# The attention loop of TensorE written as whole periods, with the token transposes inside one

## The chip, the cores and the metric

The kernel runs on one core of a Trainium2 chip. Its time is the device time of one execution in microseconds (us). Of the kernel before there are three runs: 4271.65 us median, 4270.77 lowest, 4278.08 highest. A core has five engines with programs of their own: TensorE (PE, matrix products and transposes through the identity), VectorE (DVE), ScalarE (ACT), GpSimd (POOL) and SyncE (SP, which issues DMAs). They meet only at semaphores.

## The reference

The input x is 8 batches of 512 tokens with 128 features, all float32. The result is x + attention(layernorm(x)) + layers(layernorm(x)).

```python
xn = _layernorm(x)
# attention: 16 heads of 64, over all 512 tokens of a batch
qn = q / max(|q|, EPS);  kn = k / max(|k|, EPS)
attn = softmax(qn @ kn.T * exp(min(logit_scale, MAX_LOG_SCALE)))
out = (attn @ v) @ w_out + b_out
# layers: DEPTH = 6 times
x = attn_layer(shift_tokens(x), ...) + x      # local attention in windows of 32
x = ffn_layer(shift_tokens(x), ...) + x
```

The change touches the first of the two branches alone, the attention over 512 tokens, which the kernel computes first.

## The kernel before, in words

The attention works in periods. A period is one pair of heads of one batch: 8 pairs (`PAIRS`) times 8 batches are 64 pairs, numbered n = 0 to 63, and `a` is the pair within its batch. The work is pipelined over the periods: while the scores of pair n are computed, the queries, keys and values of pair n + 2 are projected, those of n + 1 are transposed, the weights of n - 1 are multiplied with its values, and pair n - 2 goes through the output projection. So the periods run from -2 to 65.

TensorE runs in a period, in this order: scores 0 (`scores`, L1049), the projection of queries and keys (L1084) and of values (L1091), scores 1; then the transposes of queries and keys (L1111), the transposes of the reciprocal denominators (L1120), the output projection (L1127, into bank `ps_w`), scores 2, the first half of the weights times values (`values_times`, L1060), scores 3 and the second half. The first part is the function `project_pair`, from the transposes on it is `attend_pair`. A product in float32 is two passes on the chip, so a matmul of the program is two records of a trace, and two weight loads.

The others follow. ScalarE takes the exponentials (L664) and copies the transposed queries and keys out of PSUM (L690, L692; semaphores `a_qT`, `a_kT`). VectorE takes the smallest score (L812), transposes the exponentials in blocks (L820), scales the product (L830), adds the output projection to the sums (L849, semaphore `a_acc`), and holds some of the norms. GpSimd does the norms and SyncE the copies of the values through DRAM.

Once in a batch, in the period a = 5, the normalized tokens of the next batch are transposed on TensorE into `ps_w` (`transpose_tokens`, L1037), and ScalarE copies them to `xnT` (`copy_tokens`, L656, semaphore `a_xtsb`). They are first needed by the projection of the next period. This is called the token period here. The bank is also that of the output projection, which follows in the same period.

The order is written out by hand for each engine. TensorE's program is a loop over 7 batches around a loop of four passes; a pass is two periods, cut between `project_pair` and `attend_pair`. Ahead of it stand the periods -2 to 4 and the first part of 5, behind it the rest of 61 and up to 65, written out with constant numbers. In the loops the numbers to wait for are computed in registers. The columns of the output weights in `woA` are stored rotated by three pairs, so that the loop's own counter addresses them.

The later part of the kernel, the six layers, has a loop over the batches of a layer (L341) in a loop over pairs of layers (L349), which the change leaves alone.

Of the kernel before, what the change touches and what calls it, by code (L numbers as in the profile page):

```python
# [12 lines left out]
P = 128  # L13
# [7 lines left out]
DIM = 128  # L21
H, DH = 16, 64
PAIRS = H // 2
# [25 lines left out]
class Turn:  # L49
# [38 lines left out]
def build(nc, x_in, consts, a_logit, a_bout, a_wqk, a_wv, a_wo, l_wqk, l_wv, l_wo, l_scale, l_w1, l_w2, l_small, out, xd, accd, vd):  # L88
# [8 lines left out]
    with ExitStack() as ctx:  # L97
# [544 lines left out]
        def _(act):  # L642
# [25 lines left out]
            def attend(b, first, last):  # L668
                for a, i, has in periods(b, first, last):
                    if has(-1):  # L670
                        exponentials(a - 1, i - 1, 3)
                    if has(2):
                        n = i + 2
                        past(act, a_tk, n - 1)
                        for half, src in enumerate((ps_q, ps_k)):
                            act.wait_ge(a_p, n * 2 + half + 1)
                            act.activation(qkA[:, a % 2, 2 * half:2 * half + 2].rearrange("p u c -> p (u c)"), src,
                                           ACT.Copy).then_inc(a_qk, 1)
                    if has(0):
                        exponentials(a, i, 0)  # L680
                    if has(2):
                        n = i + 2
                        act.wait_ge(a_v, n + 1)
                        past(act, a_vd[a % 2], (b * (PAIRS // 2) + a // 2 + 1) * 16)
                        act.activation(vA[:, a % 2].rearrange("p k d -> p (k d)"), ps_v, ACT.Copy).then_inc(a_vsb, 1)
                    if a == 5 and not last:
                        copy_tokens(b + 1)
                    if has(1):
                        act.wait_ge(a_tq, i + 2)
                        act.activation(qTA[:, (a + 1) % 2], ps_q, ACT.Copy).then_inc(a_qT, 1)  # L690
                        act.wait_ge(a_tk, i + 2)
                        act.activation(kTA[:, (a + 1) % 2], ps_k, ACT.Copy).then_inc(a_kT, 1)  # L692
                    if has(-1):
                        n = i - 1
                        act.wait_ge(a_rb, n + 1)
                        past(act, a_ysb, n)
                        act.activation(rB, ps_v, ACT.Copy).then_inc(a_rB, 1)
                    if has(0):
                        exponentials(a, i, 1)
                        exponentials(a, i, 2)  # L700
# [302 lines left out]
        def _(pe):  # L1003
# [30 lines left out]
            def transpose_tokens(b):  # L1034
                pe.wait_ge(a_xn, b + 1)
                for u in range(NU):
                    t = nc.tensor.transpose(ps_w[:, u * P:(u + 1) * P], xnn[:, u * P:(u + 1) * P], ident)  # L1037
                t.then_inc(a_xt, 1)
# [22 lines left out]
                                                 start=(k == 0), stop=(k == SEQ // WIN - 1), skip_group_check=True)  # L1061
                return m

            def has(n0, d):

                return n0 is None or 0 <= n0 + d < NB * PAIRS

            def project_pair(m2, e, c, n0=None):

                i = m2 * 2 + e
                if has(n0, 0):
                    scores(e, i, 0)
                if has(n0, 2):
                    n = i + 2
                    if n0 == -2:
                        pe.wait_ge(a_xtsb, 1)
                    past(pe, a_ysb, i - 1)
                    if not has(n0, 0):  # L1080
# [12 lines left out]
                    m.then_inc(a_v, 1)  # L1093
                if has(n0, 0):
                    scores(e, i, 1)

            def attend_pair(m2, e, c, n0=None):

                i = m2 * 2 + e
                if has(n0, 1):
                    n = i + 1
                    pe.wait_ge(a_kn, n + 1)
                    for part, src, done in ((0, ps_q, a_tq), (1, ps_k, a_tk)):
                        if has(n0, 2):
# [6 lines left out]
                if has(n0, -1):  # L1113
                    pe.wait_ge(a_rx, i)
                    if has(n0, 2):
# [6 lines left out]
                if has(n0, -2):  # L1122
                    pe.wait_ge(a_ysb, i - 1)
                    if has(n0, 1):
                        pe.wait_ge(a_qT, i + 2)
                    for u in range(NU):
                        m = nc.tensor.matmul(ps_w[:, u * P:(u + 1) * P], oTA[:, e, u * P:(u + 1) * P],  # L1127
                                             woA[:, bass.ds(c * DIM, DIM)], start=True, stop=True)
                    m.then_inc(a_o, 1)
                if has(n0, 0):  # L1130
                    scores(e, i, 2)
                if has(n0, -1):
                    pe.wait_ge(a_rB, i)
                    if has(n0, 1):
# [6 lines left out]
                if has(n0, 0):  # L1141
                    scores(e, i, 3)
                if has(n0, -1):
                    values_times(1 - e, 1).then_inc(a_y, 1)

            def attend_all():

                first, last = 5, (NB - 1) * PAIRS + 5
                for n in range(-2, first + 1):
                    project_pair(n // 2, n % 2, (n + 2) % PAIRS, n)  # L1150
                    if n < first:
                        attend_pair(n // 2, n % 2, (n - first) % PAIRS, n)
                with pe.Fori(0, NB - 1) as b:
                    transpose_tokens(b + 1)
                    with pe.Fori(0, PAIRS // 2) as k:
                        m2 = b * (PAIRS // 2) + k + 2
                        attend_pair(m2, 1, k * 2)
                        project_pair(m2 + 1, 0, k * 2)
                        attend_pair(m2 + 1, 0, k * 2 + 1)
                        project_pair(m2 + 1, 1, k * 2 + 1)  # L1160
                for n in range(last, NB * PAIRS + 2):
                    attend_pair(n // 2, n % 2, (n - first) % PAIRS, n)
                    if n < NB * PAIRS + 1:
                        project_pair((n + 1) // 2, (n + 1) % 2, (n + 3) % PAIRS, n + 1)

            transpose_tokens(0)
            attend_all()
# [242 lines left out]
```

## Time and profile before

| | us |
|---|---|
| profiled execution, its own time | 4271.65 |
| its span, first to last instruction | 4269.8 |
| PE busy | 3947.7 (92%) |
| DVE busy | 3894.2 (91%) |
| ACT busy | 2606.0 (61%) |
| POOL busy | 2663.1 (62%) |

The span and the execution's time differ by 1.85 us, which lie around the first and the last instruction. The attention fills the first 1000 us or so (the periods end at about 1000 us), the layers the rest. Over the span 145 packets of 2.38 MB on the DMA queue q8 and 85 packets of 0.70 MB on q14 carry instructions. "Idle before" in brackets is the time the engine waited ahead of a row and what released it; "issue" means that the profile shows nothing that it waited for.

### The profile page before, as it was taken

What the parts mean: (1) busy time and instruction counts of PE and PEld (TensorE: products, weight loads), DVE (VectorE), ACT (ScalarE), POOL (GpSimd) and SP (SyncE); (2) the same over time, 40 slices, a digit from 0 to 9 for tenths busy, and PEclk for the clock granted to TensorE, in tenths of its full rate; (3) what the DMA queues carried; (4) which work ended last, traced back from release to release, by engine and by line L of the source; (5) the groups of instructions that cost most, each with busy time, mean ns of one, the idle gap of its engine ahead of it and who ended that gap; (6) DMA issues with size and microseconds to landing.
All of it is one profiled execution on the core that took longest, in us unless ns stands there. A gap on an engine that the chain in (4) does not pass through costs nothing. (4 is left out here: it accounts for less than half of the span.)

```text
span 4269.8 us, 124751 instructions
## 1 busy us (share of the span) xinstructions
PE 3947.7 (92%) x48616; PEld 2740.7 (64%) x48616; DVE 3894.2 (91%) x4863; ACT 2606.0 (61%) x3780; POOL 2663.1 (62%) x4596
## 2 busy tenths in 40 slices
PE   5999999997899999999999999999999999999996
PEld 3666666664666666666666666666666666666664
DVE  5888888886999999999999999999999999999994
ACT  3556666663566666666666666666666666666663
POOL 3555555553666666667667676666766667667673
PEclk9999999998999999999999999999999999999999
DMA  4445545442000011000110001100011000010000
GB/s 112 90 91 97 97 91 99 96 90 58 22 17 16 17 29 30 16 17 17 30 29 16 17 16 30 29 17 17 17 29 30 16 17 16 20 38 16 18 16 14
DMA packets 342438, 165.06 MB, mean 39 GB/s; under 512 B 114240, under 2 KB 337472, under 8 KB 341184
## 3 DMA queue, kind: packets, MB, share of 16 engines
q1 hardware_dynamic: 342208, 161.99, 17.1%
q8 instruction: 145, 2.38, 0.2%
q14 instruction: 85, 0.70, 0.1%
HBM read 115.67 MB, written 33.69 MB: 35 GB/s over the span
## 5 line engine op out<-in xcount | busy, mean ns | idle before, releaser
L616 POOL TENSOR_TENSOR pn<-es,rden 128x1024 f32<-128x1024 f32 x192 | 366.7, 1910 | 691.9 <-DVE rden L940 691.9
L707 ACT ACTIVATE y<-ps 128x1024 f32<-128x1024 f32 x384 | 372.3, 1021 | 506.8 <-PE ps L1175 506.7
L620 POOL TENSOR_TENSOR t<-t 128x1024 f32<-128x1024 f32 x192 | 454.7, 2368 | 88.1 <-DVE t L892 88.1
L664 ACT ACTIVATE t<-ps,amx 128x512 f32<-128x512 f32 x512 | 347.9, 689 | 241.3 <-DVE amx L812 241.3
L892 DVE TENSOR_TENSOR t<-ps,tabl 128x512 f32<-128x512 f32 x768 | 490.8, 681 | 0.0
L890 DVE TENSOR_TENSOR t<-ps,tabl 128x1024 f32<-128x1024 f32 x384 | 467.0, 1216 | 18.9 <-ACT sq L723 13.3
L622 POOL TENSOR_TENSOR t<-t 128x1024 f32<-128x1024 f32 x192 | 452.8, 2358 | 4.8 <-DVE t L892 4.8
L994 DVE TENSOR_TENSOR qn<-t,rn 128x2048 f32<-128x2048 f32 x192 | 438.1, 2282 | 4.9 <-POOL rn L398 4.9
L950 DVE TENSOR_REDUCE ss<-sq 128x32 f32<-128x2048 f32 x192 | 436.9, 2275 | 0.0
L1024 PEld LDWEIGHTS ps<-cst,qn 128*128 128x128 f32 x3072 | 350.9, 142 | 117.0 <-issue 60.7
L812 DVE TENSOR_REDUCE amx<-ps 128x2 f32<-128x1024 f32 x256 | 311.0, 1215 | 120.9 <-PE ps L1049 120.8
L1236 PE MATMUL ps<-acc,y 128*128 128x128 f32 x3072 | 368.3, 279 | 36.6 <-ACT qT L727 32.3
L1236 PE MATMUL ps<-wm,y 128*128 128x128 f32 x3072 | 365.7, 277 | 33.8 <-ACT qT L727 33.8
L1236 PEld LDWEIGHTS ps<-acc,y 128*128 128x128 f32 x3072 | 353.1, 193 | 57.5 <-issue 57.4
L1236 PEld LDWEIGHTS ps<-wm,y 128*128 128x128 f32 x3072 | 350.2, 192 | 53.9 <-issue 53.9
L1024 PE MATMUL ps<-cst,qn 128*128 128x128 f32 x3072 | 371.8, 275 | 14.0 <-DVE qn L994 10.3
L1289 PE MATMUL ps<-kpad,qT 128*32 128x128 f32 x12288 | 383.9, 278 | 0.0
L1289 PEld LDWEIGHTS ps<-kpad,qT 128*32 128x32 f32 x12288 | 331.0, 111 | 45.5 <-issue 44.4
L1018 PE MATMUL ps<-wm,xT 128*128 128x512 f32 x768 | 357.8, 609 | 0.9 <-ACT xT L750 0.7
L1018 PE MATMUL ps<-acc,xT 128*128 128x512 f32 x768 | 355.2, 605 | 0.0
L820 DVE STREAM_TRANSPOSE kpad<-t 128x1024 f32<-128x1024 f32 x256 | 315.4, 1232 | 0.0
L1049 PE MATMUL ps<-qk 64*128 64x512 f32 x1024 | 290.0, 644 | 4.3 <-ACT t L664 3.5
(135 smaller groups left out, 8213.1 us busy)
## 6 DMA issues: line engine op xcount, KB each, us to landing
y<-values_dram SPq DMA_DIRECT2D x128, 256.0 KB, 5.1
wm<-values_dram SPq DMA_DIRECT2D x128, 256.0 KB, 4.9
values_dram<-qT SPq DMA_DIRECT2D x64, 256.0 KB, 2.3
tokens_dram<-x SPq DMA_DIRECT2D x96, 128.0 KB
xs<-tokens_dram SPq DMA_DIRECT2D x192, 64.0 KB, 1.8
xw<-tokens_dram SPq DMA_DIRECT2D x192, 64.0 KB, 1.9
xsh<-x SPq DMA_DIRECT2D x48, 128.0 KB
xsh<-x SPq DMA_DIRECT2D x48, 127.0 KB
```

Source lines behind the costliest of these rows:

```text
L616: nc.gpsimd.tensor_tensor(heads(pn[:], H), heads(es[:], H), rden[:].unsqueeze(2).to_broadcast([P, H, KEYS]), ALU.mult).then_inc(l_p, 1)
L620: nc.gpsimd.tensor_tensor(t1[:, 0:INNER], t1[:, 0:INNER], t2[:, 0:INNER], ALU.add).then_inc(l_rotq, 1)
L622: nc.gpsimd.tensor_tensor(t1[:, INNER:2 * INNER], t1[:, INNER:2 * INNER], t2[:, INNER:2 * INNER], ALU.add).then_inc(l_rotk, 1)
L707: return act.activation(y[:].rearrange("p h (w q) -> p w h q", w=NW)[:, 2 * half:2 * half + 2], src.rearrange("p (w h q) -> p w h q", w=2, ...
L890: nc.vector.tensor_tensor(t13, q3, tabl[:, 0, u, i].unsqueeze(1).to_broadcast([P, H, DH]), ALU.mult)
L892: sine = nc.vector.tensor_tensor(t23[:, :, lo:lo + DH // 2], q3[:, :, hi:hi + DH // 2], tabl[:, 1, u, i, lo:lo + DH // 2].unsqueeze(1).to_ ...
L950: nc.vector.tensor_reduce(ss[:], heads(sq[:], 2 * H), X, ALU.add).then_inc(l_ss, 1)
L994: nc.vector.tensor_tensor(heads(qn[:], 2 * H), heads(t1, 2 * H), rn[:].unsqueeze(2).to_broadcast([P, 2 * H, DH]), ALU.mult).then_inc(l_qn, 1)
L1018: m = nc.tensor.matmul(pool[:, s * 512:(s + 1) * 512], src, wqkL[v][:, i * INNER + s * 512:i * INNER + (s + 1) * 512], start=True, stop=True)
L1024: t = nc.tensor.transpose(pool[:, a * P:(a + 1) * P], src[:, i * INNER + a * P:i * INNER + (a + 1) * P], ident)
L1236: m = nc.tensor.matmul(ps_o, y[:, h], mhL[s.v][:, slot(h)], start=(h == 0), stop=(h == H - 1))
L1289: m = nc.tensor.matmul(pool1[w * WIN:(w + 1) * WIN, a * 2 * KEYS:(a + 1) * 2 * KEYS], qT[:, a, w * WIN:(w + 1) * WIN], kpad[:, 2 * a:2 * a ...
```

## The change

TensorE's periods are written as one function `period`, and the loops are cut between periods rather than inside one. The periods -2 to 5 stand ahead of the loop. The loop over batches runs 6 times; its body is a loop of three passes over two periods (a = 6, 7, 0, 1, 2, 3), and then two more periods written out (a = 4, 5). The periods 54 to 65 stand behind it. The transposes of the tokens, which stood ahead of the transposes of queries and keys in the token period, now stand behind them, and wait for `a_acc`; the output projection of that period waits for `a_xtsb`. The output projection no longer waits for `a_qT` in any period. On ScalarE the copy of the tokens follows the copies of queries and keys. The output weights are stored rotated by four pairs.

```diff
@@ ScalarE
-                    if a == 5 and not last:
-                        copy_tokens(b + 1)
                     if has(1):
                         act.wait_ge(a_tq, i + 2)
                         act.activation(qTA[:, (a + 1) % 2], ps_q, ACT.Copy).then_inc(a_qT, 1)
                         act.wait_ge(a_tk, i + 2)
                         act.activation(kTA[:, (a + 1) % 2], ps_k, ACT.Copy).then_inc(a_kT, 1)
+                    if a == 5 and not last:
+                        copy_tokens(b + 1)
@@ TensorE, after the transposes of queries and keys
+                if tokens is not None:
+                    past(pe, a_acc, i - 2)
+                    transpose_tokens(tokens)
...
                 if has(-2):
                     pe.wait_ge(a_ysb, i - 1)
-                    if has(n0, 1):
-                        pe.wait_ge(a_qT, i + 2)
+                    if tokens is not None:
+                        pe.wait_ge(a_xtsb, tokens + 1)
                     for u in range(NU):
...
-                first, last = 5, (NB - 1) * PAIRS + 5
-                for n in range(-2, first + 1):
-                    project_pair(n // 2, n % 2, (n + 2) % PAIRS, n)
-                    if n < first:
-                        attend_pair(n // 2, n % 2, (n - first) % PAIRS, n)
-                with pe.Fori(0, NB - 1) as b:
-                    transpose_tokens(b + 1)
-                    with pe.Fori(0, PAIRS // 2) as k:
-                        m2 = b * (PAIRS // 2) + k + 2
-                        attend_pair(m2, 1, k * 2)
-                        project_pair(m2 + 1, 0, k * 2)
-                        attend_pair(m2 + 1, 0, k * 2 + 1)
-                        project_pair(m2 + 1, 1, k * 2 + 1)
-                for n in range(last, NB * PAIRS + 2):
-                    attend_pair(n // 2, n % 2, (n - first) % PAIRS, n)
-                    if n < NB * PAIRS + 1:
-                        project_pair((n + 1) // 2, (n + 1) % 2, (n + 3) % PAIRS, n + 1)
+                periods_of(-2, 8)
+                with pe.Fori(0, NB - 2) as b:
+                    with pe.Fori(0, 3) as k:
+                        for e in range(2):
+                            period(b * (PAIRS // 2) + k + 3, e, k * 2 + e)
+                    for e in range(2):
+                        period(b * (PAIRS // 2) + 6, e, 6 + e, None, b + 2 if e else None)
+                periods_of((NB - 1) * PAIRS - 2, PAIRS + 4)
```

The instructions of the other engines, ScalarE's copy of the tokens apart, are the same and in the same order. Three places of the programs follow.

TensorE before, the middle of an ordinary period of the inner loop, from the transposes of the denominators (L1120) to the first half of the values (L1060); a wait that hangs on a register's value stands at an instruction of its own:

```order
L1116 REGISTER_ALU [waits a_rx]
L1120 MATMUL ps<-cst,pT 128x128 [waits a_vsb]
L1120 MATMUL ps<-cst,pT 128x128 x3
L1127 ISA [waits a_qT,a_ysb]
L1127 MATMUL ps<-wo,es 128x128 x4
```

TensorE in the change, the same place:

```order
L1113 REGISTER_ALU [waits a_rx]
L1117 MATMUL ps<-cst,pT 128x128 [waits a_vsb]
L1117 MATMUL ps<-cst,pT 128x128 x3
L1124 REGISTER_ALU [waits a_ysb]
L1124 MATMUL ps<-wo,es 128x128 x4
```

Only the wait for `a_qT` is gone. In the token period of the change, the last of the loop's body, it reads as follows, with the transposes of the tokens at L1037:

```order
L1105 MATMUL ps<-cst,qn 128x128 x3
L1035 REGISTER_ALU [waits a_acc]
L1037 MATMUL ps<-cst,pn 128x128 [waits a_xn]
L1037 MATMUL ps<-cst,pn 128x128 x3
L1113 REGISTER_ALU [waits a_rx]
L1117 MATMUL ps<-cst,pT 128x128 [waits a_vsb]
L1117 MATMUL ps<-cst,pT 128x128 x3
L1124 MATMUL ps<-wo,es 128x128 [waits a_xtsb,a_ysb]
L1124 MATMUL ps<-wo,es 128x128 x3
```

On ScalarE in the token period (L656 is the copy of the tokens) the difference is this:

```order
+L688 ACTIVATE qk<-ps 128x512 [waits a_tq]
+L690 ACTIVATE qk<-ps 128x512 [waits a_tk]
 L656 ACTIVATE xnT<-ps 128x512 [waits a_xt]
-L690 ACTIVATE qk<-ps 128x512 [waits a_tq]
-L692 ACTIVATE qk<-ps 128x512 [waits a_tk]
 L697 ACTIVATE pn<-ps 128x512 [waits a_ysb,a_rb]
```

The copy has moved behind the two copies of queries and keys. Before, both loops of TensorE jump back at one place, behind scores 1, with two periods between the start of the inner loop and that place (1306 instructions when each matmul is counted as two passes of a load and a product, and the registers' instructions are added; 1326 from the start of the outer one). In the change the inner loop has 1305, and the outer loop jumps back over four periods, 2621 instructions.

## Rows read from the trace of the kernel before

**Rows 1.** Timeline, output projections of PE: start us, duration us, instruction.

```profile
256.59 1.15 PE L1127 MATMUL ps<-wo,es 128*128 x8
...
270.73 1.15 PE L1127 MATMUL ps<-wo,es 128*128 x8
...
372.70 1.15 PE L1127 MATMUL ps<-wo,es 128*128 x8
```

**Rows 2.** Timeline of all engines, one ordinary period of the loop.

```profile
581.94 0.65 DVE L830 TENSOR_TENSOR es<-ps,pn 128x512 f32<-128x512 f32 x1
...
582.74 1.99 PE L1084 MATMUL ps<-wm,xnT 128*128 x8 [0.25 <-DVE es L830]
...
586.61 1.09 PE L1111 MATMUL ps<-cst,qn 128*128 128x128 f32 x8
...
587.30 0.60 ACT L690 ACTIVATE qk<-ps 128x512 f32<-128x512 f32 x1
...
587.54 0.60 PE L1120 MATMUL ps<-cst,pT 128*128 128x128 f32 x4
...
587.80 0.59 ACT L692 ACTIVATE qk<-ps 128x512 f32<-128x512 f32 x1
...
588.17 1.15 PE L1127 MATMUL ps<-wo,es 128*128 x8
...
589.36 0.69 DVE L849 TENSOR_TENSOR acc<-acc,ps 128x512 f32 x1 [0.26 <-PE ps L1127]
```

**Rows 3.** Timeline, a token period in the loop.

```profile
602.80 0.65 PE L1037 MATMUL ps<-cst,pn 128*128 128x128 f32 x4
...
603.49 0.60 ACT L656 ACTIVATE xnT<-ps 128x512 f32<-128x512 f32 x1
...
604.83 1.15 PE L1127 MATMUL ps<-wo,es 128*128 x8
```

**Rows 4.** Timeline of PE, code ahead of the loop, and the loop's first pass.

```profile
91.39 1.13 PE L1127 MATMUL ps<-wo,es 128*128 128x128 f32 x8
...
105.27 1.13 PE L1127 MATMUL ps<-wo,es 128*128 128x128 f32 x8
...
111.07 0.65 PE L1060 MATMUL ps<-kpad,y 32*64 32x128 f32 x19 [1.75 <-issue]
...
121.48 1.13 PE L1127 MATMUL ps<-wo,es 128*128 128x128 f32 x8
...
137.91 1.15 PE L1127 MATMUL ps<-wo,es 128*128 x8
...
168.77 1.15 PE L1127 MATMUL ps<-wo,es 128*128 x8
```

**Rows 5.** DMA queues that carry instructions, 60 to 250 us: packets, MB, share.

```profile
q8 instruction: 15, 0.25, 0.5%
q14 instruction: 9, 0.07, 0.2%
```

**Rows 6.** The same queues, 260 to 930 us; q8 has no row there.

```profile
q14 instruction: 6, 0.05, 0.0%
```

**Rows 7.** Timeline of PE, first turn of a layer; the second half includes L349's jump back.

```profile
2116.19 3.70 PE L1018 MATMUL ps<-wm,xT 128*128 128x512 f32 x8
...
2133.39 3.70 PE L1018 MATMUL ps<-wm,xT 128*128 128x512 f32 x8
...
2648.80 3.70 PE L1018 MATMUL ps<-acc,xT 128*128 128x512 f32 x8
...
2653.94 0.76 PE L1024 MATMUL ps<-cst,qn 128*128 128x128 f32 x5 [1.44 <-issue]
...
2656.95 2.61 PE L1024 MATMUL ps<-cst,qn 128*128 128x128 f32 x11 [2.25 <-issue]
...
2670.74 3.70 PE L1018 MATMUL ps<-acc,xT 128*128 128x512 f32 x8
```

**Rows 8.** Busy time by stretch: us, PE, PEld, DVE, ACT, POOL, PEclk, DMA share, GB/s.

```profile
2656.00:2660.00 4.00, 3.05 (x14) 2.98 (x15) 0.84 (x3) 2.03 (x3) 2.53 (x2) 0.51 0.74 250
```

More of the change, by code:

```diff
@@ L1062, in values_times, with period, has @@
                 return m
-            def has(n0, d):
-                return n0 is None or 0 <= n0 + d < NB * PAIRS
-            def project_pair(m2, e, c, n0=None):
+            def period(m2, e, c, n0=None, tokens=None):
                 i = m2 * 2 + e
-                if has(n0, 0):
+                def has(d):
+                    return n0 is None or 0 <= n0 + d < NB * PAIRS
+                if has(0):
                     scores(e, i, 0)
-                if has(n0, 2):
+                if has(2):
                     n = i + 2
@@ L1079, in project_pair @@
                     past(pe, a_ysb, i - 1)
-                    if not has(n0, 0):
+                    if not has(0):
                         past(pe, a_qk, n * 2)
@@ L1093, in project_pair @@
                     m.then_inc(a_v, 1)
-                if has(n0, 0):
+                if has(0):
                     scores(e, i, 1)
-            def attend_pair(m2, e, c, n0=None):
-                i = m2 * 2 + e
-                if has(n0, 1):
+                if has(1):
                     n = i + 1
@@ L1105, in attend_pair @@
                     for part, src, done in ((0, ps_q, a_tq), (1, ps_k, a_tk)):
-                        if has(n0, 2):
+                        if has(2):
                             pe.wait_ge(a_qk, (n + 1) * 2 + part + 1)
@@ L1112, in attend_pair @@
                         m.then_inc(done, 1)
-                if has(n0, -1):
+                if tokens is not None:
+                    past(pe, a_acc, i - 2)
+                    transpose_tokens(tokens)
+                if has(-1):
                     pe.wait_ge(a_rx, i)
-                    if has(n0, 2):
+                    if has(2):
                         pe.wait_ge(a_vsb, i + 3)
@@ L1121, in attend_pair @@
                     m.then_inc(a_rb, 1)
-                if has(n0, -2):
+                if has(-2):
                     pe.wait_ge(a_ysb, i - 1)
-                    if has(n0, 1):
-                        pe.wait_ge(a_qT, i + 2)
+                    if tokens is not None:
+                        pe.wait_ge(a_xtsb, tokens + 1)
                     for u in range(NU):
@@ L1129, in attend_pair @@
                     m.then_inc(a_o, 1)
-                if has(n0, 0):
+                if has(0):
                     scores(e, i, 2)
-                if has(n0, -1):
+                if has(-1):
                     pe.wait_ge(a_rB, i)
-                    if has(n0, 1):
+                    if has(1):
                         pe.wait_ge(a_qT, i + 2)
@@ L1140, in attend_pair, with periods_of @@
                     values_times(1 - e, 0)
-                if has(n0, 0):
+                if has(0):
                     scores(e, i, 3)
-                if has(n0, -1):
+                if has(-1):
                     values_times(1 - e, 1).then_inc(a_y, 1)
+            def periods_of(first, count):
+                for n in range(first, first + count):
+                    b, a = n // PAIRS, n % PAIRS
+                    period(n // 2, n % 2, (a + 2) % PAIRS, n, b + 1 if a == 5 and n >= 0 and b + 1 < NB else None)
             def attend_all():
-                first, last = 5, (NB - 1) * PAIRS + 5
-                for n in range(-2, first + 1):
-                    project_pair(n // 2, n % 2, (n + 2) % PAIRS, n)
-                    if n < first:
-                        attend_pair(n // 2, n % 2, (n - first) % PAIRS, n)
-                with pe.Fori(0, NB - 1) as b:
-                    transpose_tokens(b + 1)
-                    with pe.Fori(0, PAIRS // 2) as k:
-                        m2 = b * (PAIRS // 2) + k + 2
-                        attend_pair(m2, 1, k * 2)
-                        project_pair(m2 + 1, 0, k * 2)
-                        attend_pair(m2 + 1, 0, k * 2 + 1)
-                        project_pair(m2 + 1, 1, k * 2 + 1)
-                for n in range(last, NB * PAIRS + 2):
-                    attend_pair(n // 2, n % 2, (n - first) % PAIRS, n)
-                    if n < NB * PAIRS + 1:
-                        project_pair((n + 1) // 2, (n + 1) % 2, (n + 3) % PAIRS, n + 1)
+                periods_of(-2, 8)
[6 more added lines that the diff above has]
+                periods_of((NB - 1) * PAIRS - 2, PAIRS + 4)
             transpose_tokens(0)
@@ L1390 @@
         "a_wv": wqkv_a[:, 2 * INNER:],
-        "a_wo": np.roll(pairs_of_heads(get["L0_attn_w_out"]).reshape(P, PAIRS, DIM), -3, 1).reshape(P, -1),
+        "a_wo": np.roll(pairs_of_heads(get["L0_attn_w_out"]).reshape(P, PAIRS, DIM), PAIRS // 2, 1).reshape(P, -1),
         "l_wqk": wqkv[:, :, 0:2 * INNER],
```

## The prediction

> **What bounds the kernel now.** I read the timeline of TensorE over the attention first, for the length of a period; then the timeline of all engines over one period, for the chain that closes it; then the timeline over code that runs for the first time; and last the DMA queues that carry instructions. The layers are not touched, so only the first 1000 us can change.
>
> The output projections mark the periods. In the loop an ordinary one takes 270.73 - 256.59 = 14.14 us, and the eight of a batch 372.70 - 256.59 = 116.11 us [rows 1]. One period closes as a chain through two engines [rows 2]: VectorE's scaling L830 starts at 581.94, TensorE's projection L1084 has waited 0.25 us for it and starts at 582.74; TensorE then runs without a gap to the transposes (586.61, 587.54) and the output projection (588.17), and VectorE's sum L849 waits 0.26 us for that, from where VectorE is busy until the next L830. So what starts the output projection earlier, or later, moves the whole period, up to about 0.26 us. GpSimd, SyncE and ScalarE have time to spare, except where TensorE waits for one copy.
>
> **The wait that goes.** The output projection waits for `a_qT`, ScalarE's copy L690. That copy ends at 587.30 + 0.60 = 587.90, and the projection starts 0.27 us later, at 588.17. Without the wait it could follow the four transposes L1120. Eight transposes take 587.54 - 586.61 = 0.93 us, so four take 0.47, and the start would be 588.01: 0.16 us earlier [rows 2]. `a_ysb`, which stays, was given long before (L830 at 581.94). The next thing late is again L849, which has 0.26 us of idle time to give, so the gain passes through. Of the 48 periods that stay in loops 42 are not token periods: 42 x 0.16 = -6.7 us. The bounds are 0 (something else of the register work stands there) and 0.26 (all that L849 can move), which is also the difference to code with constant numbers, 105.27 - 91.39 = 13.88 us [rows 4]: 0 to -10.9 us. Periods 54 to 60 leave the loop for such code: 7 x (13.88 - 14.14) = -1.8 us, apart from the fetching of it, below.
>
> **The token period.** Before, the tokens come first: L1037 at 602.80, the copy L656 at 603.49, and the output projection at 604.83, 2.03 us after the first transpose [rows 3]. In the change ScalarE copies queries and keys first. Counted from the first transpose, the second of these copies ends after (587.80 + 0.59) - 586.61 = 1.78 us [rows 2]; the tokens' copy follows with 0.60 [rows 3], and the output projection starts some 0.15 us later (estimated as half of the 0.27 above, since this wait sits on the matmul itself): 2.53 us, 0.50 more than before. L849 follows directly, so nothing hides it. Seven times: +3.5 us. The bounds are 0 (hidden) and 0.9 us (1.78 + 0.60 + 0.27 = 2.65 is 0.62, and some for `rB`, ScalarE's next copy): 0 to +6.3. The 0.5 us of TensorE for the transposes is paid before and after alike, and the new `a_acc` wait is for a sum two periods old: nothing.
>
> **The code that must be fetched again.** This is the large term. Code that runs for the first time is slower. Two periods with constant numbers took 121.48 - 91.39 = 30.09 us, where two at 13.88 make 27.76: 2.33 us lost, and the trace has TensorE idle for 1.75 us within a run of L1060, waiting for nothing it shows [rows 4]. The first two periods of the loop took 168.77 - 137.91 = 30.86 us against 2 x 14.14 = 28.28: 2.58 us. That is 1.2 us a period. Later passes lose nothing [rows 1]. The queues fit this: q8 brings 15 packets, 0.25 MB, while the code up to the end of the loop is first run [rows 5], and none from 260 to 930 us, while the loops repeat [rows 6]. So two periods (1326 instructions) stay in the engine. Code larger than what it holds comes again each time: the jump back over two layers brings both idle gaps of rows 7.
>
> The new outer loop jumps back over four periods, 2621 instructions. At 0.25 MB for the some 4100 instructions up to the end of the loop before, about 60 bytes each (an estimate from rows 5 and the counts of the program), that is 0.16 MB, ten packets, twice the loop that is known to stay. That TensorE starved although it was given packets only as it went [rows 4, 5] speaks for a store that is small and filled little ahead, so I take it that four periods do not stay. Then periods fetched that were not before: two more up to the end of the loop's first pass, 5 x 4 = 20 in the later passes of the outer loop (its inner loop stays), and seven more behind it (54 to 60): 29 x 1.2 = +34.8 us. Bounds, with the fetch: from 0.5 us a period (a store refilled while the inner loop repeats) to 1.3: +15 to +38.
>
> The jump itself is the price of one row pair. The first turn of a layer takes 2133.39 - 2116.19 = 17.20 us, and with the jump back 2670.74 - 2648.80 = 21.94: 4.74 us, of which 1.44 + 2.25 us are idle gaps [rows 7], and the rest is TensorE at a granted clock of 0.51, its lower level of 1.2 GHz, once it had stood idle [rows 8]. Five such jumps (six passes): +23.7 us. Bounds: 1.8 us each, one gap such as that of rows 4, to 8 us, since here the fetch meets the values' transfer, which SyncE issues at the end of every second half of the values: +9 to +40. The inner jump has moved behind L1060, where TensorE has no long matmul to cover it, but it comes ahead of scores 0 and the 0.25 us that L1084 waits anyway [rows 2]: nothing.
>
> The row on the first pass stands beside a rule of the Trainium skill, "Runtime: NRT & Kernel Launch", section on the mechanics of instruction fetch. It says that TensorE holds 128 KiB, 2048 instructions, refilled in blocks of 16 KiB, and that a taken branch to a page not held stalls the engine. By it 1326 instructions stay and 2621 do not, and the trace agrees as far as it goes, with no packet from 260 to 930 us. The same section holds that the streaming of straight code is mostly hidden; the 1.75 us gap says otherwise here, and a rival below takes it.
>
> **The sum.** -6.7 - 1.8 + 3.5 + 34.8 + 23.7 = +53.5 us. The profiled execution has a span of 4269.8 us and 1.85 us around it, 4271.65, which is the median of the runs: 4325 us, 1.3% slower.
>
> **The rivals.**
> - *The jumps cost, the stream doesn't* (4291 us). Once the jump has landed, packets arrive ahead of need, as they do in most of the layers' code. Then -6.7 - 1.8 + 3.5 + 23.7 = +18.7. For it: period 91.39 to 105.27 was new code and lost nothing [rows 4]. Against it: its neighbour lost 2.33 us, and so did the loop's first pass.
> - *The body stays* (4277 us). If 2621 instructions are held, only nine more periods are new code, 9 x 1.2 = 10.8, and the sum is 10.8 - 6.7 - 1.8 + 3.5 = +5.8. For it: no row gives the size of the store, only that two periods fit. Against it: the starving in rows 4.
> - *Faster* (4262 us). The place is the output projection of each loop period: if the body stays, new code costs nothing extra (as from 91.39 to 105.27), and dropping the wait is worth the full 0.26 us that L849 can move, then 49 x -0.26 = -12.7 and +3.5: -9.2 us. It decides if the store holds four periods; with one jump of 4.74 us in each outer pass it is already lost.
>
> **How the numbers follow.** Forecast 0.66; jumps alone 0.10; body stays 0.16; faster 0.08. From no change this kernel's measurement can tell about 0.2%, 8.5 us: 4263.1 to 4280.2. The faster case falls below, three quarters of "body stays" (0.12) within, all else above: faster 0.08, same 0.12, slower 0.80. The forecast's own range takes the terms' bounds not all at once: 4300 to 4348. To leave out no more than 2 in 10, the whole range goes down into "body stays": 4272 to 4348.
>
> **What would show it.** In the changed kernel's trace: q8 packets spread over 260 to 930 us, some 10 in each 116 us, instead of none; right behind the second half of the values of each token period, every 116 us, a gap of 2 to 5 us at scores 0 on TensorE with no releaser, perhaps with a lower granted clock behind it; gaps of 1 to 2 us inside L1060 in the first and the seventh period of each outer pass; ordinary inner periods at 13.98 us instead of 14.14; in the token period an output projection released by ScalarE's L656. The prediction is wrong if q8 stays empty in the loop, if the gaps are hidden behind VectorE, or if the ordinary period doesn't shorten.

## The result and the profile after

The changed kernel takes 4337.96 us (median of 4 runs, 4333.52 to 4342.2) against 4272.8 us (4270.77 to 4278.08): ratio 1.015 with a 95% interval of 1.0133 to 1.0168, so 1.5% slower. Forecast were 4325 us in a range of 4272 to 4348. Sign and range held; several of the terms behind them did not, as shown below.

The profiled execution took 4332.56 us, with a span of 4330.7. The busy times of the other engines barely differ from before: work was not added, gaps were, and TensorE ran part of it at the lower clock. Busy times of the page (us, share of the span, instructions), and the code queue's packets, MB and share over the whole span:

```profile
PE 3969.2 (92%) x48616; PEld 2753.4 (64%) x48616; DVE 3898.8 (90%) x4863; ACT 2606.0 (60%) x3780; POOL 2662.2 (61%) x4596
...
q8 instruction: 224, 3.67, 0.4%
```

PE is busy 21.5 us longer (3947.7 before) in the same number of matmuls, and q8 brings 224 packets instead of 145. Where the 60.9 us between the two profiled executions lie follows from the output projections, which mark the periods. The last one starts at 999.35 before:

```profile
999.35 1.16 PE L1127 MATMUL ps<-wo,es 128*128 128x128 f32 x8 [0.78 <-DVE es L830]
```

and at 1065.03 in the changed kernel:

```profile
1065.03 1.16 PE L1124 MATMUL ps<-wo,es 128*128 128x128 f32 x8 [0.80 <-DVE es L830]
```

The attention is 65.7 us longer, and what follows it (to the end of the span) 4.8 us shorter: 3265.7 instead of 3270.5 us. Inside the attention +5.2 us come ahead of the token period's projection at 261.77 (256.59 before), +50.0 in the five batches that begin with the outer jump (261.77 to 892.12, against 256.59 to 836.97), and +10.5 in the code behind the loop.

One pass of the outer loop shows what happens. Timeline of PE over the jump in the changed kernel; the instruction at 401.38 is the first behind the jump:

```profile
387.49 1.13 PE L1124 MATMUL ps<-wo,es 128*128 128x128 f32 x8 [0.45 <-ACT xnT L656]
...
393.32 0.59 PE L1049 MATMUL ps<-qk 64*128 64x512 f32 x1 [0.48 <-issue]
393.83 2.08 PE L1060 MATMUL ps<-kpad,y 32*64 32x128 f32 x127
397.04 0.26 PE L1060 MATMUL ps<-kpad,y 32*64 32x128 f32 x1 [1.14 <-issue]
401.38 2.08 PE L1049 MATMUL ps<-qk 64*128 64x512 f32 x4 [4.07 <-issue]
403.39 3.46 PE L1084 MATMUL ps<-wm,xnT 128*128 x8
...
410.10 1.06 PE L1124 MATMUL ps<-wo,es 128*128 x8
...
429.51 0.26 PE L1060 MATMUL ps<-kpad,y 32*64 32x128 f32 x1 [1.34 <-issue]
...
433.32 0.44 PE L1060 MATMUL ps<-kpad,y 32*64 32x128 f32 x5 [0.52 <-issue]
434.13 1.13 PE L1049 MATMUL ps<-qk 64*128 64x512 f32 x4 [0.38 <-issue]
...
462.34 1.13 PE L1049 MATMUL ps<-qk 64*128 64x512 f32 x4 [0.47 <-issue]
...
496.46 1.06 PE L1124 MATMUL ps<-wo,es 128*128 128x128 f32 x8
513.38 1.13 PE L1124 MATMUL ps<-wo,es 128*128 128x128 f32 x8 [0.45 <-ACT xnT L656]
```

The last matmul of scores 3 comes 0.48 us late and the last one of the values 1.14, then scores 0 waits 4.07 us for nothing that the profile shows, and then scores and projection take 2.08 and 3.46 us instead of 1.13 and 1.99 [rows 2]. The stretches around it (us, busy time and count of PE, PEld, DVE, ACT, POOL, granted clock, DMA share, GB/s) say why:

```profile
397.00:401.00 4.00, 0.26 (x1) 0.00 (x0) 0.69 (x1) 0.00 (x0) 0.30 (x1) 0.82 0.70 145
401.00:405.00 4.00, 3.62 (x8) 1.86 (x9) 1.50 (x2) 0.00 (x0) 0.00 (x0) 0.50 0.80 126
```

The granted clock is 0.50 behind the gap, the lower level of 1.2 GHz, the picture of rows 8 again. The gap stops the other engines with it. From one output projection to the next, the eight periods of this pass beside those of before (372.70 to 488.71):

| | a = 6, jump | 7 | 0 | 1 | 2 | 3 | 4 | 5, token | sum |
|---|---|---|---|---|---|---|---|---|---|
| before | 14.14 | 14.13 | 14.14 | 14.34 | 14.14 | 14.33 | 14.14 | 16.65 | 116.01 |
| after | 22.61 | 13.86 | 16.47 | 14.08 | 14.13 | 14.07 | 13.75 | 16.92 | 125.89 |

The period with the jump is 8.5 us longer, and the one of a = 0, at the end of the first pair behind it, 2.3 us (the gaps of 1.34, 0.52 and 0.38 us above). All five jump periods are of 22.3 to 22.9 us, and their gaps at scores 0 of 4.03 to 4.37. Waits of PE in the attention, us in total, times, longest; first the changed kernel, to 1060 us:

```profile
PE ps L1060 <- issue: 33.7, 43, 2.2
PE ps L1049 <- issue: 26.8, 19, 4.4
PE ps L1084 <- DVE es L830: 16.1, 20, 2.3
```

and the kernel before, to 1000 us:

```profile
PE ps L1084 <- DVE es L830: 27.1, 55, 2.4
PE ps L1060 <- issue: 11.7, 21, 1.8
```

Waits without a releaser grow from 11.7 to 60.5 us, while the wait for VectorE shrinks: VectorE has caught up while TensorE stood.

### The profile page after: what moved, and what is told of

It reads as the page before. It is cut to its first block and busy times, and to the rows that moved or that the text cites. A ratio compares the mean times of both kernels' runs of the same rounds, so it can differ in the third digit from the quotient of the medians.

```text
span 4330.7 us, 124520 instructions
## 1 busy us (share of the span) xinstructions
PE 3969.2 (92%) x48616; PEld 2753.4 (64%) x48616; DVE 3898.8 (90%) x4863; ACT 2606.0 (60%) x3780; POOL 2662.2 (61%) x4596
## 5 line engine op out<-in xcount | busy, mean ns | idle before, releaser
L1049 PE MATMUL ps<-qk 64*128 64x512 f32 x1024 | 300.6, 658 | 33.0 <-issue 26.8
```

## The experiments

The theory on trial was that TensorE keeps the code of a loop up to some size between 1326 and 2621 instructions, and that beyond it each pass pays for a jump and for streamed code. Rivals: it is the cut of the loops and not their size; the bulk transfer of the values holds the fetch up; the removed wait or the tokens' place does it.

**e1_unroll: the kernel before with a larger body, everything else as it was.**

```diff
-                    with pe.Fori(0, PAIRS // 2) as k:
+                    with pe.Fori(0, PAIRS // 2 - 1) as k:
...
+                    (the same four calls for the last two periods, written out)
```

> The kernel before with one edit: the last of the four passes of TensorE's inner loop is written out behind it, so the outer loop jumps back over four periods (2606 instructions) instead of two, at the old place behind scores 1. Order, waits and all other engines are as before. Theory (size of the body): the code no longer fits, six jumps and the fetching of some 24 periods come back; from the changed kernel's trace, 8.2 us a jump and 2.1 us a pass in stalls, that is +50 to +65 us, with some 60 packets on q8 between 260 and 930 us. Rival (the place of the jump, right behind the values): here the jump stands where it did, so the jump costs little, 0 to 1 us, and only the stream is paid, +5 to +15 us. Second rival (order and waits are to blame): no change.

Measured: 4320.26 us against 4275.19 (ratio 1.0106, 1.0091 to 1.0122), 45 us slower where 50 to 65 were expected. Each batch takes 122.5 to 123.7 us instead of 116.1, and q8 brings 66 packets between 260 and 930 us, where rows 6 have none. Timeline of PE around two of the six jumps, which stand behind scores 1 here and ahead of L1037:

```profile
374.96 3.68 PE L1084 MATMUL ps<-wm,xnT 128*128 128x256 f32 x8 [1.75 <-DVE es L830]
...
381.34 0.65 PE L1037 MATMUL ps<-cst,pn 128*128 128x128 f32 x4 [0.75 <-issue]
...
385.06 0.94 PE L1127 MATMUL ps<-wo,es 128*128 x6 [1.21 <-issue]
...
390.46 0.46 PE L1060 MATMUL ps<-kpad,y 32*64 32x128 f32 x12 [1.41 <-issue]
...
505.31 1.11 PE L1037 MATMUL ps<-cst,pn 128*128 128x128 f32 x4 [2.67 <-issue]
506.21 1.92 PE L1111 MATMUL ps<-cst,qn 128*128 128x128 f32 x8
```

Size alone, without the new cut, without the tokens' new place and with the wait still there, makes the kernel slower by 45 us. But the gaps around the jump, at L1037 and L1127, are smaller: 2.46, 0.75 + 1.21, 2.67, 2.07 + 0.50, 2.53 + 0.50 and 0.47 + 1.05 us at the six jumps, 1.5 to 3.0 us each, against 4.03 to 4.37. Where it is a single one, at the first and the third, the transposes behind it run at the lower clock (granted clock 0.50 from 505 to 508 us; 1.11 us where L1037 takes 0.65 at 381.34). The 3.68 us of L1084 at 374.96 are the lower clock too, but they stand ahead of the jump, behind a wait for VectorE. The jump comes behind long matmuls (projections and scores), in the changed kernel behind 128 short ones. That TensorE's sequencer has more work queued ahead of the jump here is only argued.

**e2_cut: the change's cut with a small body.** The inner loop is the whole batch again (1307 instructions); the tokens' transposes stand between two periods. The waits and ScalarE's copy that go with it, as the expectation names them, are left out here.

```diff
-                    with pe.Fori(0, 3) as k:
+                    pe.wait_ge(a_ysb, b * PAIRS + 5)
+                    transpose_tokens(b + 1)
+                    with pe.Fori(0, PAIRS // 2) as k:
                         for e in range(2):
...
-                    for e in range(2):
-                        period(b * (PAIRS // 2) + 6, e, 6 + e, None, b + 2 if e else None)
```

> The changed kernel with a small body: the loop is cut between periods as in the change, but the inner loop has all four passes and the outer body is two periods (1307 instructions). To make that possible the tokens are transposed between two periods, behind a wait for the scaled product, and copied last in the token period; the next projection waits for the copy. That costs about 2 us a batch, 14 us, which the changed kernel doesn't pay. Theory (size): nothing is fetched in the loop, so it is 50 us faster than the change less these 14: 4275 to 4300 us. Rival (the jump behind the values costs 8 us by itself): seven jumps stay, and it is 4330 us or more.

Measured: 4276.54 us against 4275.19, ratio 1.0003 (0.9993 to 1.0012), no difference, where 4275 to 4300 us were expected. Code queue between 260 and 930 us:

```profile
q8 instruction: 12, 0.20, 0.1%
```

All twelve come after 830 us, with the code behind the loop; up to 830 us there is none, where the changed kernel has 52 of its 62. A batch takes mostly 115.5 us. The inner loop's jump stands between the values and scores 0 here too. Timeline of PE there:

```profile
412.31 1.13 PE L1049 MATMUL ps<-qk 64*128 64x512 f32 x4 [0.33 <-issue]
```

So the cut between periods comes cheap when the body stays. It is not the cut alone that is measured: this kernel lacks the wait for `a_qT` too, which alone gives 15 us in e4, and the tokens' new place takes about as much back. The 61 us between this kernel and the changed one (4337.96 - 4276.54) lie in the body's size, the place of the tokens apart.

**e3_flat: the change without any loop in the attention.**

```diff
-                periods_of(-2, 8)
-                with pe.Fori(0, NB - 2) as b:
...
+                periods_of(-2, NB * PAIRS + 4)
```

> The changed kernel without any loop on TensorE in the attention: all 68 periods written out with constants, no jump. Theory: only the stream is paid. By the prediction's 1.2 us a new period it would be 53 x 1.2 = 64 us above before less some 14 us for constants, 4320 us. By the changed kernel's trace, where a pass lost only 2.1 us in its four fetched periods, 0.5 us a period: 4272 + 27 - 14 + 2 = about 4287 us. If 4285 to 4295, the jumps are the larger part of the change's cost; if 4320 or more, the stream is.

Measured: 4302.58 us (ratio 1.0063, 1.0048 to 1.0079), between the two figures expected, 4287 and 4320. No jump, so no gap of 4 us, but the gaps in the values come all along. Code queue between 260 and 930 us, and such a gap on PE:

```profile
q8 instruction: 107, 1.75, 1.1%
```

```profile
414.80 0.32 PE L1060 MATMUL ps<-kpad,y 32*64 32x128 f32 x1 [1.38 <-issue]
```

From 152.53 to 880.27 us 48 periods take 15.16 us each; undisturbed ones would be (7 x 13.76 + 16.90) / 8 = 14.15. That is 1.0 us for each streamed period, a little under the 1.2 of the prediction. Straight code costs more than a loop that stays, and less here than a loop that doesn't.

The Trainium skill, "Runtime: NRT & Kernel Launch", section on the mechanics of instruction fetch, says that streaming is mostly hidden, and that kernels prefer full unrolling for the price of a taken branch. The first half is not borne out here, at 1.0 us a streamed period. The second holds against the body of 2621 instructions (4302.58 against 4337.96 us); against a resident body (4276.54) the measurement says the opposite, by 26 us.

**e4_wait: the removed wait alone.** In the kernel before, the output projection waits for a number of `a_xtsb` that was reached long ago (and that the token period really needs), instead of `a_qT`; outside the loops it has neither.

```diff
                     pe.wait_ge(a_ysb, i - 1)
-                    if has(n0, 1):
-                        pe.wait_ge(a_qT, i + 2)
+                    if copied is not None:
+                        pe.wait_ge(a_xtsb, copied)
...
-                        attend_pair(m2, 1, k * 2)
+                        attend_pair(m2, 1, k * 2, None, b + 2)
```

> The kernel before, its loops and order kept, with the output projection's wait for the transposed queries replaced by one for the tokens' copy, which was given long before. Theory (the wait is on the chain of the period): 0.16 us in each of some 54 periods, -6 to -10 us. Rival (VectorE or the register work takes its place): 0 to -3 us.

Measured: 4260.19 us against 4275.19, ratio 0.9963 (0.9950 to 0.9977), 15 us faster where 6 to 10 were expected. Timeline of two ordinary periods:

```profile
338.85 1.06 PE L1127 MATMUL ps<-wo,es 128*128 x8
...
352.26 0.60 PE L1120 MATMUL ps<-cst,pT 128*128 128x128 f32 x4
...
352.70 1.06 PE L1127 MATMUL ps<-wo,es 128*128 x8
...
353.68 1.13 PE L1049 MATMUL ps<-qk 64*128 64x512 f32 x4
...
353.79 0.69 DVE L849 TENSOR_TENSOR acc<-acc,ps 128x512 f32 x1
```

The period is 13.85 us instead of 14.14. The projection follows the transposes by 0.44 us (0.63 in rows 2), and scores 2 follows it by 0.98 instead of 1.08 us (574.03 to 575.11 in the kernel before); L849 waits no longer. That is all of the 0.26 us that L849 had to give and 0.03 more, not the 0.16 of the prediction's step.

**e5_burst: is it the values' transfer?** The changed kernel with only two of the sixteen blocks in each but the first transfers of the values, so most values are left out.

```diff
+                        part = slice(0, SEQ // WIN if first and i < 2 else 2)
...
-                            sp.dma_start(vrep[v][g * WIN:(g + 1) * WIN],
-                                         vd[a % PAIRS].rearrange("(k p) d -> p k d", p=WIN)).then_inc(a_vr[v], 16)
+                            sp.dma_start(vrep[v][g * WIN:(g + 1) * WIN, part],
+                                         vd[a % PAIRS].rearrange("(k p) d -> p k d", p=WIN)[:, part]).then_inc(a_vr[v], 16)
```

> The changed kernel with small transfers of the values: from the third pair on SyncE copies only 2 of 16 blocks of keys into vrep (32 KB an issue instead of 256 KB), so most pairs are multiplied with values of earlier pairs; this is the part of the computation that it leaves out, the instructions of TensorE are the same. In the changed kernel these transfers start just when TensorE jumps back. Theory (the fetch behind the jump meets the burst): the gap at scores 0 shrinks from 4.0 to 4.4 us to 2 or 3, and the jump period from 22.3 us to about 19, in all 10 to 20 us faster than the change. Rival (the place alone): the gap stays at 4 us, and the time within 3 us of the change's 4338.

Measured: 4332.9 us against 4278.28, ratio 1.0121 (1.0104 to 1.0138). The DMA share from 272 to 276 us, at the first jump, falls from 1.01 to 0.08, but the five batches that begin with the outer jump take 632.5 us together (630.4 in the changed kernel), and the gap stays (timeline of PE at a later jump):

```profile
399.45 2.08 PE L1050 MATMUL ps<-qk 64*128 64x512 f32 x4 [4.05 <-issue]
```

The transfer does not make the gap; that rival has fallen, and so has the expected gain of 10 to 20 us.

**e6_body2239 and e7_body1855: where is the edge?** The changed kernel with 3 and with 6 of the 16 window steps of weights times values left out (so their sums are incomplete). That shortens the outer body to 2239 and 1855 instructions and leaves the cut alone. Of each there is a single run.

```diff
                 for k in range(part * 8, part * 8 + 8):
+                    if k in (3, 4, 11):            # e7: (3, 4, 5, 10, 11, 12)
+                        continue
```

> The changed kernel without three of the sixteen blocks of keys (k = 3, 4, 11) in the weights times values, so the outer loop's body is 2239 instructions instead of 2621; that product is left incomplete. Theory (a store of some 2048 instructions): it is still too large, q8 has 40 to 55 packets between 260 and 930 us and the gap of some 4 us stands at every jump. Rival (the cost is the form of the loop, not its size): the same as well. It is the upper of two bounds.

> The same with six blocks left out (k = 3, 4, 5, 10, 11, 12), so the body is 1855 instructions, while loops, jumps, order and waits are those of the change. Theory (a store of some 2048 instructions): it stays; q8 has no packet once the loop has run once, the jump costs less than 0.5 us and no run of L1060 stalls. Rival (form of the loop): the gaps of the change stay.

Measured: 4290.89 and 4265.31 us, beside 4278.28 of the kernel before. Waits of PE without a releaser at scores 0, up to 1060 us, and the code queue between 260 and 930 us; first at 2239:

```profile
PE ps L1049 <- issue: 29.5, 19, 5.0
...
q8 instruction: 58, 0.95, 0.6%
```

then at 1855:

```profile
PE ps L1049 <- issue: 10.8, 5, 4.9
...
q8 instruction: 28, 0.46, 0.3%
```

At 2239 every jump stalls (jump periods of 20.1 to 20.7 us, ordinary ones 13.85), with 58 packets on q8 where 40 to 55 were expected; 12 of them come after 830 us, as 10 of the 28 at 1855 do. At 1855 every second one does: the jump periods are 13.92, 19.71, 13.92, 18.62, 13.92 us. So the theory, which had this body stay, was half wrong. Timeline of PE at a jump that stalls, and at the next, where scores 0 waits 0.47 us for ScalarE (at the two others without a stall the same 0.47 us stand as issue):

```profile
378.54 2.08 PE L1049 MATMUL ps<-qk 64*128 64x512 f32 x4 [4.90 <-issue]
...
495.97 1.13 PE L1049 MATMUL ps<-qk 64*128 64x512 f32 x4 [0.47 <-ACT t L664]
```

Bodies of 1305 to 1326 instructions never stall so, 1855 stalls at every second jump, 2239 and 2621 at each. The section of the Trainium skill named above has 2048 instructions for TensorE, in blocks of 256. The rows agree as far as a body of 2239 does not stay; they do not place the edge, and 1855, which is under 2048, is not yet safe. That the refilling in whole blocks ahead of need explains the alternation is an argument, no run tells it. The same section's window of two pages for a branch isn't borne out on TensorE: some 1300 instructions, five such blocks, jump back with no packet on q8. The prediction had put that rule as one of pages that are not held, by which 1326 stay, and in that form it agrees.

**e8_copylate: the tokens' copy last on ScalarE,** on top of e4.

```diff
-                    if a == 5 and not last:
-                        copy_tokens(b + 1)
                     if has(1):
...
                         act.activation(kTA[:, (a + 1) % 2], ps_k, ACT.Copy).then_inc(a_kT, 1)
+                    if a == 5 and not last:
+                        copy_tokens(b + 1)
```

> The kernel of the run without the wait, with one more edit: ScalarE copies the tokens behind the transposed queries and keys, as the change has it, and TensorE keeps its order. Theory: in the token periods the output projection waits for that copy, 0.4 to 0.7 us later than without the edit, and the other periods stay at 13.85 us: +3 to +5 us over seven of them. Rival: hidden, nothing.

Measured: 4269.6 us in a single run, where e4 has 4260.19. Token periods are 17.48 to 17.49 or 18.91 to 19.17 us (16.40 or 18.01 to 18.07 in e4), and the period behind them 13.95 instead of 13.85: 1.1 to 1.2 us a batch, 8 in all, where 3 to 5 were expected. One token period more than in e4 is of the longer kind, with the lower clock (four of six in the loop, not three), which is some 1.6 us besides. Timeline of a token period:

```profile
255.68 0.60 ACT L656 ACTIVATE xnT<-ps 128x512 f32<-128x512 f32 x1
...
256.54 1.15 PE L1127 MATMUL ps<-wo,es 128*128 x8 [1.00 <-ACT xnT L656]
```

Here TensorE waits 1.00 us. In the changed kernel, where its transposes of queries and keys come first too, it waits 0.45. The two moves belong together: with ScalarE's alone the token period is 1.1 us longer than e4's, with both 0.5.

**e9_normalize: a version that beats both.** In e4's token periods L1084 waits 2.36 us for L830, because VectorE does the three operations on the next tokens (L800, L803, L806) between scores and scaling. Here the two that normalize (L804 and L807 in this kernel) go behind the reciprocal of a = 4, into idle time of VectorE, and the bias's addition to the same place of a = 5; with e4's edit, and with the loops as before.

```diff
-                    if a == 4 and not last:
-                        normalize_tokens(b + 1)
...
                         nc.vector.reciprocal(ardn[:, (a - 1) % 2], aden[:, (a - 1) % 2]).then_inc(a_rd, 1)
+                    if a in (4, 5) and not last:
+                        normalize_tokens(b + 1, a - 4)      # 0: the two that normalize, 1: bias
```

> The kernel of the run without the wait (4260 us) with one more edit on VectorE: the three operations that normalize the next batch's tokens (0.7 us each) no longer stand between scores 2 and 3 of period 4, where TensorE waits 2.4 us for the next scaled product, but in VectorE's idle time of 1.7 us ahead of scores 1, two in period 4 and one in period 5. Theory: the wait of 2.4 us falls to 0.3 us, and with it the lower clock that follows it in every second batch: 2.1 us in each of seven batches, and 1.6 us more in three or four: -15 to -20 us, about 4243 us. Rival (the two do not fit into the idle time, and scores 1 and 2 are late instead): 0 to -5 us.

Measured: 4238.48 us (4234.19 to 4243.22, 5 runs) against 4276.29, ratio 0.991 (0.9897 to 0.9924), and 22 us below e4, where 15 to 20 were expected. VectorE in a = 4, then PE's waits to 1000 us:

```profile
345.03 0.16 DVE L843 RECIPROCAL ardn<-aden 128x8 f32<-128x8 f32 x1
345.11 0.64 DVE L804 TENSOR_TENSOR pn<-acc,mv 128x512 f32 x1
345.88 1.32 DVE L807 TENSOR_TENSOR pn<-pn,rstd 128x512 f32<-128x512 f32 x1
347.12 1.21 DVE L818 TENSOR_REDUCE amx<-ps 128x2 f32<-128x1024 f32 x1
...
PE ps L1090 <- DVE es L836: 12.8, 54, 0.3
```

The longest wait for the scaling is 0.3 us now (L836 is L830 of before), where it was 2.4, and their sum falls from 27.1 to 12.8 us. The token period takes 14.39 us, a batch 111.75 instead of 116.1. One operation, L807, reads 1.32 us here and 0.69 for the same in e4; the idle time covers it.

## Why the prediction came out as it did

The mechanism was right in its main step: the body of 2621 instructions does not stay, each pass fetches it again, and both the jump and the streamed code cost time. e1 and e2 show it from both sides: size alone brings the packets and most of the time, the new cut with a small body neither. Of the rivals, the body that stays (4277 us) and the faster kernel (4262) fall by rows 6 against q8's 62 packets now, and the stream that costs nothing (4291; its sum makes 4290) by e3. Five terms were off.

- **The jump, +4.74 us each: under-sized.** The period with it is 8.47 us longer. The rows give 8.11 of it: gaps of 0.48 + 1.14 us ahead of the jump, 4.07 at it, and 0.95 + 1.47 us more in scores and projection at the lower clock. The first two I count to the stream, since e3 has such a gap (1.38 us ahead of a last matmul) without any jump, and e6, which has 0.31 us of them alone, has jump periods 6.3 to 6.9 us longer than its ordinary ones. That leaves 8.47 - 1.62 = 6.9 us for the jump. The split is an argument: e6's gap at scores 0 is larger (4.6 to 5.0 us), and its TensorE waits 0.3 to 0.9 us for VectorE in ordinary periods, which hides a part of its jump. The step took its price from L349's jump [rows 7], where the gaps are 1.44 + 2.25 us. Its upper bound of 8 us was meant for a fetch that meets the values' transfer, which e5 refuted. e1's smaller gaps at another place suggest that the price of a jump depends on what stands ahead of it.
- **The streamed code, 4 x 1.2 = 4.8 us a pass: over-sized.** The gaps are 0.48 + 1.14 + 1.34 + 0.52 = 3.5 us. The period of a = 4, which the step had stall, takes 13.75 us, no longer than undisturbed code, and has no such gap. Over 48 streamed periods in e3 the rate was 1.0 us. The two errors cancel in part: 8.9 us a pass by the steps, 9.99 measured. So the forecast time is closer than its terms, and that is luck.
- **The wait, -0.16 us a period: under-sized.** e4 shows -0.29. The step counted four transposes and named the 0.26 us that L849 could give as the bound; the bound was the better price.
- **The inner jump behind the values, "nothing": wrong.** Inner periods without a jump ahead gain what the wait gives (a = 7: 14.13 to 13.86; a = 1: 14.34 to 14.08; a = 3: 14.33 to 14.07). The one of a = 2, whose scores 0 starts 0.47 us late behind the jump, takes 14.13 us as before, where e4 has 13.85. So a jump to code that is there costs 0.28 us here once no long matmul stands ahead of it. It is not a fixed price: in the third of the five passes the same gap is 0.35 us and the period 13.95, and in e2, with gaps of some 0.33 us, it is 13.93 to 14.00. The 13.98 us that the prediction forecast for ordinary inner periods is no usual value in the changed kernel: they are 13.86, 14.07 and 14.13.
- **The token period, +0.50: right in its releaser, over-sized against the kernel before.** L656 releases the projection after 0.45 us, and the period is 0.27 us longer (16.92 against 16.65). Against e4, which lacks the wait as well, it is 0.52: the step left out that this period gains from the removed wait too.

In sum the five passes with a jump brought +50.0 us where the steps give 5 x 8.9 = 44.5; the way to the first of them +5.2 (some +2.3 by the steps: two new periods and two token periods, less what the seven other periods of the loop's first pass gain); the code behind the loop +10.5 (7 x 1.2 - 1.8 = 6.6). That is 65.7 instead of 53.5.

What is left, -4.8 us, lies in the layers, which the prediction held for untouched. The same instructions stand there, but at other places of the program. Timeline of PE at L349's jump in the changed kernel:

```profile
2712.14 3.70 PE L1018 MATMUL ps<-acc,xT 128*128 128x512 f32 x8
...
2717.16 1.96 PE L1024 MATMUL ps<-cst,qn 128*128 128x128 f32 x16 [1.31 <-issue]
...
2730.71 3.70 PE L1018 MATMUL ps<-acc,xT 128*128 128x512 f32 x8
```

The turn takes 18.57 us with one gap, where rows 7 have 21.94 and two, which is 3.4 of the 4.8 us. The other runs, whose layers have the same instructions, give more prices of this jump: the turn takes 18.6 to 18.8 us in e1, e2, e3, e5, e6 and e7, 20.4 in e4, 20.6 in e9 and 21.6 in e8. Where there is a second gap, it comes after 5 of the 16 matmuls before, 7 in e4, e8 and e9, 13 in e1 and 14 in e6; e4, e8 and e9 have one and the same program on TensorE. That fits a place within the blocks that are fetched, but no run moved the code alone, so this is only argued. The row from which the prediction priced its jump, 4.74 us, was the dearest of the eleven kernels, and still too low for the new jump: the one jump gave no price for the other.

Of what the prediction named as signs, three came as named: q8's packets (62 between 260 and 930 us, 10 or 11 in each 116), the gap at scores 0 (4.07 us) with the lower clock behind it, and L656 as the releaser. Gaps in the values came too, but at the end of the first pair and of the token period, not in the first and the seventh period. Ordinary periods did shorten, though not to 13.98.

## What to carry to other kernels

Count a loop's instructions on its engine before unrolling any of it: here some 1300 stayed, 1855 stalled at every second jump and 2239 at each, and one jump to missing code cost some 7 us behind short matmuls, over twenty times what the removed wait gave in a period. If a loop can't be made to fit, straight code was cheaper than a loop that is fetched again in each pass, and a resident loop was cheaper than both. Look for the gain in the waits themselves: an engine's stray operations moved into its idle time, with one wait less, brought 0.9% where new loops cost 1.5%.

## What the runs showed of the hardware that was not expected

- A gap of 4.0 to 5.0 us behind the jump to code that isn't held, and then the lower clock; around the same kind of jump behind long matmuls the gaps were 1.5 to 3.0 us together (e1), and L349's jump cost between 1.4 and 4.7 us in eleven kernels with the same layers (turns of 18.6 to 21.9 us, 17.20 without the jump).
- A body of 1855 instructions that stalls at every second jump, in turn over the five jumps of its one run.
- A jump to code that is held leaves 0.33 to 0.50 us at the next matmul when only short matmuls stand ahead of it, and costs 0.1 to 0.3 us of the period (e2 and the changed kernel).
- In e4 the same wait of 2.36 us lets the granted clock fall in every second batch only. Stretches of e4 around it (columns as above), in two batches, one behind the other:

```profile
249.00:254.00 5.00, 4.34 (x24) 3.26 (x25) 3.23 (x5) 3.18 (x9) 2.34 (x3) 1.00 0.88 129
363.00:368.00 5.00, 4.58 (x18) 4.02 (x20) 2.63 (x4) 2.70 (x8) 2.34 (x3) 0.68 0.81 119
```

The token period is 16.40 us with the first and 18.01 with the second. In e8, with a wait of 2.29 to 2.36 us, the clock falls in four of six, not in turn. Without that wait (e9) all are 14.39; why it falls in some batches and not in others stays open.
